# Local attention: row maxima and biases of two steps taken in one operation, with VectorE's order of work turned round

## What was changed

The four score banks become two tiles of two banks each. One reduction takes the maxima of steps s and s+1 over both banks, and one GpSimd instruction makes both biases; both are issued for even s only. ScalarE waits for the pair's bias. In VectorE's list the low half of s-1 now stands ahead of the maxima of s+2 (and s+3), where it stood behind them.

```diff
-        sc = [ph.ps(f"sc{x}", [P, 512]) for x in range(SB)]
+        sc2 = [ph.ps(f"sc{x}", [P, 2, 512]) for x in range(SB // 2)]
+        sc = [sc2[x // 2][:, x % 2, :] for x in range(SB)]
...
-                    act.wait_ge(bias_ready, s + 1)
+                    act.wait_ge(bias_ready, s // 2 + 1)
...
             def maxima(s):
-                dve.wait_ge(sc_ready, s + 1)
-                dve.tensor_reduce(neg_max[:, s % SB:s % SB + 1], sc[s % SB][:, 0:keys], AX.X, ALU.max,
+
+                dve.wait_ge(sc_ready, s + 2)
+                dve.tensor_reduce(neg_max[:, s % SB:s % SB + 2], sc2[s % SB // 2][:, :, 0:keys], AX.X, ALU.max,
                                   negate=True).then_inc(max_ready, 1)
...
-            for s in range(2):
-                maxima(s)
+            maxima(0)
             for s in range(STEPS + 4):
-                if s + 2 < STEPS:
-                    maxima(s + 2)
                 if 1 <= s <= STEPS:
                     low(s - 1)
+                if s + 2 < STEPS and s % 2 == 0:
+                    maxima(s + 2)
                 if s >= 6 and s % 4 == 2:
                     add_up(s // 4 - 1)
...
             def biases(s):
-                pool.wait_ge(max_ready, s + 1)
+                pool.wait_ge(max_ready, s // 2 + 1)
                 passed(pool, marker)
-                pool.tensor_scalar(bias[:, s % SB:s % SB + 1], neg_max[:, s % SB:s % SB + 1], exp_scale,
+                pool.tensor_scalar(bias[:, s % SB:s % SB + 2], neg_max[:, s % SB:s % SB + 2], exp_scale,
                                    math.log(PROB_SCALE), ALU.mult, ALU.add).then_inc(bias_ready, 1)
...
-            for s in range(2):
-                biases(s)
+            biases(0)
             for s in range(STEPS + 4):
-                if s + 2 < STEPS:
+                if s + 2 < STEPS and s % 2 == 0:
                     biases(s + 2)
```

## The computation

```python
attn = jnp.einsum("bnijd,bnijkd->bnijk", q, k_nb)         # q scaled by HD ** -0.5
attn = jax.nn.softmax(attn, axis=-1)                 # over the K*K neighbours
out = jnp.einsum('bnijk,bnijkd->bnijd', attn, v_nb)      # 8 heads of 32 channels
```

## Baseline

| | |
|---|---|
| time, median of 3 runs | 5199.66 us (5188.77 to 5206.85) |
| profiled execution: its time and its span | 5201.37 us, 5199.5 us |
| first and last start of a score matmul, l0 and l2 together | 229.7 and 2199.5 us |
| l0, 390 to 520 us: busy VectorE, ScalarE, TensorE | 130.00, 122.34, 123.87 us; granted clock 1.00 |
| l0, the same 130 us: ScalarE instructions | 314 |
| l2, 1930 to 2060 us: busy VectorE, ScalarE, TensorE | 123.00, 126.03, 114.74 us; granted clock 1.00 |
| l2, the same 130 us: ScalarE instructions | 412 |

### One profiled run, no edit

How to read it: one execution, slowest core, us unless ns; L and a number is a source line. 1 busy time by engine, 2 the same in 40 slices (tenths; PEclk the granted TensorE clock), 3 DMA queues, 4 the chain that set the end, 5 groups by cost and what they waited for, 6 DMA issues and landing times. The chain is left out here.

```text
span 5199.5 us, 135422 instructions
## 1 busy us (share of the span) xinstructions
PE 4538.5 (87%) x49113; PEld 2950.6 (57%) x49113; DVE 3860.0 (74%) x7312; ACT 3768.8 (72%) x5816; POOL 2448.8 (47%) x3042
## 2 busy tenths in 40 slices
PE   6799979996765788879767999999999999999997
PEld 4466646663533466656543566656665666566666
DVE  7799976663226789834356888888888888888883
ACT  5699954441216989956434799989998999899992
POOL 4433323330003634333145566666666666666664
PEclk9999989998777899989878899999999999999999
DMA  5666522116265567522267101010101010010106
GB/s 168 180 135 139 114 72 61 54 47 175 60 185 161 178 144 150 106 86 84 89 198 218 30 4 38 4 36 4 38 4 38 4 35 7 15 25 5 37 5 200
DMA packets 561524, 433.35 MB, mean 83 GB/s; under 512 B 226587, under 2 KB 542109, under 8 KB 549533
## 3 DMA queue, kind: packets, MB, share of 16 engines
q1 hardware_dynamic: 550173, 411.97, 30.8%
q10 hardware_dynamic: 11008, 16.78, 0.9%
HBM read 268.91 MB, written 159.74 MB: 82 GB/s over the span
## 5 line engine op out<-in xcount | busy, mean ns | idle before, releaser
L639 POOL TENSOR_TENSOR ga_p_lo<-ga_p,ga_p_hi 128x512 f16<-128x512 f32 x1281 | 1459.6, 1156 | 803.9 <-DVE ga_p_lo L800 745.5
L781 DVE TENSOR_REDUCE ga_part_max<-ga_mx 128x1 f32<-128x512 f32 x2096 | 1377.8, 686 | 173.0 <-PE ga_mx L655 162.6
L750 ACT ACTIVATE ga_p<-ga_st 128x1024 f32<-128x1024 f32 x1027 | 1051.0, 1023 | 245.2 <-PE ga_st L673 185.0
L753 ACT ACTIVATE ga_p_hi<-ga_st 128x1024 f16<-128x1024 f32 x1026 | 1045.6, 1019 | 0.7 <-issue 0.7
L655 PE MATMUL ga_mx<-ga_k_hh,ga_q_hl 128*128 128x512 f16 x2096 | 809.4, 386 | 66.9 <-DVE ga_part_max L781 43.1
L691 PE MATMUL ga_o_ps<-ga_v,ga_p_hi 128*128 128x65 f16 x8192 | 859.3, 193 | 6.9 <-issue 4.0
L693 PE MATMUL ga_o_ps<-ga_v,ga_p_hi 128*128 128x64 f16 x8192 | 861.3, 195 | 0.0
L695 PE MATMUL ga_o_ps<-ga_v,ga_p_lo 128*128 128x65 f16 x8192 | 856.7, 192 | 0.0
L691 PEld LDWEIGHTS ga_o_ps<-ga_v,ga_p_hi 128*128 128x128 f16 x8192 | 761.4, 96 | 97.5 <-issue 15.3
L693 PEld LDWEIGHTS ga_o_ps<-ga_v,ga_p_hi 128*128 128x128 f16 x8192 | 760.4, 97 | 58.6 <-issue 6.1
L671 PE MATMUL ga_st<-ga_q_hl,ga_k_hh 128*128 (+1 forms) x2054 | 781.8, 381 | 11.5 <-issue 10.4
(11 more groups left out here) (236 smaller groups left out, 8615.3 us busy)
## 6 DMA issues: line engine op xcount, KB each, us to landing
qk_local<-f_qks SPq DMA_DIRECT2D x128, 256.0 KB, 2.7
l_q<-qk_local SPq DMA_DIRECT2D x128, 256.0 KB, 5.1
l_k<-qk_local SPq DMA_DIRECT2D x128, 256.0 KB, 7.8
v_local<-f_vs SPq DMA_DIRECT2D x32, 520.0 KB, 3.6
att_local<-l_o SPq DMA_DIRECT2D x64, 256.0 KB
t_a<-att_local SPq DMA_DIRECT2D x32, 512.0 KB
x<-t_y SPq DMA_DIRECT2D x128, 128.0 KB
f_x<-x SPq DMA_DIRECT2D x32, 512.0 KB, 4.4
```

What stands on the lines that cost most here:

```text
L639: pool.tensor_tensor(p_lo[kp % RING][:, h, :], p32[kp % RING][:, h, :], p_hi[kp % RING][:, h, :], ALU.subtract).then_inc(low_pool, 1)
L750: act.activation(p32[kp % RING][:, :, :], st[kp % ST][:, :, :], ACT.Exp, scale=exp_scale)
L753: act.activation(p_hi[kp % RING][:, :, :], st[kp % ST][:, :, :], ACT.Exp, scale=exp_scale).then_inc(exp_done, 1)
L781: dve.tensor_reduce(part_max[:, k // KC, part:part + 1], mx[x][:, :], AX.X, ALU.max).then_inc(mx_read, 1)
```

## Forecast, written ahead of the run

The prediction took a two-step ring of waits, longer than any engine's own work, to bound both local attentions, adding 198 us and 145 us: 5200 + 343 = 5543 us, between 5470 and 5630.

## On the chip

The edit cost 6.3% of the run time.

The changed kernel takes 5529.15 us (median of four runs, 5520.72 to 5535.34) against 5201.76 us for the kernel before in the same comparison: ratio 1.0633, 95% interval 1.0619 to 1.0648. It is 327 us slower.

What follows compares the result with a forecast made beforehand.

Steps and rivals of the forecast that it cites:

- The ring: Both local attentions: maxima, bias, exp, high half, low half take 2.64 us (first) and 1.99 us (second) for two steps.
- the time after: Changed kernel's two local attentions: 675 us in the first and 509 us in the second, for 512 steps each.
- The sum: Whole kernel: 5200 + 343 = 5543 us, with chance 0.95 of being slower.
- the term for before: Local attentions in the kernel before: 477 us and 364 us, from 0.931 and 0.710 us a step in their middles.
- The lower granted clock: TensorE idling more could lower its granted clock and make the time longer than forecast; no size given.
- The new order closes the ring: VectorE's list, low half before next maxima: the ring spans two steps instead of three, costing 198 and 145 us more.
- The saving of the merged operation: VectorE's maxima: one reduction start-up fewer for every two steps, about 0.06 us a pair, lost in idle time.
- The way to the other side: VectorE's low half always ready early, no ring closed: only shorter reductions count, about 5169 us; chance of faster 0.03.

## Review

### Why the prediction was right, and where it was short

**The ring, and the time after: right.** The prediction said that with the low half of s-1 ahead of the maxima of s+2 a ring of maxima, bias, exponential, high half and low half closes within two steps, and that it is longer than the work of any engine. A ring here is a chain of waits that comes back to its own start. This one is the main cause of the 327 us. The timeline after has exactly these five instructions in a closed turn of 2.62 us in the first attention (2.64 was forecast). VectorE, full before, is busy for 93 of 130 us. Two runs bear it out. Turning the order round in the kernel before, with no other edit, cost 192 us. In the changed kernel one more bias instruction on GpSimd, which is idle most of the time, lengthened the ring from 2.62 to 2.87 us and the kernel by 124 us. The ring's length explains both attentions: 675 and 509 us were forecast, 672 and 512 were measured.

**The sum: 14 us high, in the term for before.** 5543 us were forecast and 5529 measured. The two attentions were put at 477 + 364 = 841 us before, from the pace in their middles; from first maxima to last sum they took 484 + 375 = 859. The term that was mis-sized is the pace of a stage taken from its middle and used for all of it. These are the first 101 us of the second attention, first in the kernel before and then in the changed one (stretch and its length in us; busy time and instructions of TensorE, weight loads, VectorE, ScalarE and GpSimd; granted clock, DMA share, GB/s):

```profile
1829.00:1880.00 51.00, 43.02 (x502) 32.36 (x501) 43.39 (x158) 44.43 (x143) 17.95 (x79) 0.90 0.61 137
1880.00:1930.00 50.00, 43.29 (x537) 32.51 (x536) 45.25 (x167) 46.08 (x150) 19.44 (x84) 0.96 0.65 139
...
2020.90:2071.00 50.10, 36.15 (x396) 24.65 (x394) 33.08 (x97) 33.85 (x111) 9.29 (x37) 0.94 0.57 127
2071.00:2122.00 51.00, 35.19 (x410) 23.60 (x408) 33.69 (x104) 35.07 (x117) 10.15 (x39) 1.00 0.40 86
```

From ScalarE's instructions, nine to four steps, the kernel before made 130 steps where the middle's pace would have made 142, about 9 us of the 18; its granted clock was 0.90 and 0.96. The changed kernel made 101 where its middle's pace makes 102, with 0.94 and 1.00. That fits a ring without TensorE in it, but no run parted the clock from the stage's start. The other 9 us lie elsewhere in the two stages. The lower granted clock that the prediction named as a danger did not come: over the whole program it was 0.942, against 0.941 before.

**"The new order closes the ring": only half of it.** The prediction blamed the order and took the merging of two steps into one operation as the part that saves. The runs show that the merging costs as much alone. With the merged maxima put back ahead of the low half, which undoes the order and keeps the pairing, the kernel still took 5397 us, 197 us over before. That order has a second ring of 2.39 us: the 0.80 us maxima hold up a low half, the turning two steps later (there are two turn banks) and the values of the low half's own step wait for it, scores stand behind both in TensorE's list, and the pair's maxima wait for both scores. A second bias instruction, worth 124 us in the changed kernel, costs 3 us there, which is within the noise, so this ring does not pass through the bias. Pairing only the biases in the kernel before, with VectorE's list untouched, cost 264 us. The costs of order and merging do not add up (192 and 197, but 327 for both), since they close different rings. The changed kernel has the ring of the order, made longer by the merged reduction: 2.29 us with the order alone, and 2.62 with the reduction of 0.79 in place of 0.47. An estimate from these durations and those of the second attention (0.52 in place of 0.33) is 192 + 82 + 49 = 323 us, against 327 measured.

**The saving of the merged operation: right, and lost.** 0.80 us was forecast for the merged reduction and 0.79 measured in the first attention, 0.53 and 0.52 in the second. With the merged reduction made by two side by side in the same place, the kernel took 23 us more, and the two attentions in the profiled executions 31 us more. So the operation does save 0.04 to 0.06 us a pair over 512 pairs (forecast 0.06), inside a ring that costs more than ten times as much. By the Trainium skill, "VectorE: DVE Perf Modes", section "The TRN2 errata — SBUF-src ops pay a fixed extra latency per instruction", a VectorE operation from PSUM takes 120 cycles and one for each element at 0.96 GHz; an estimate from it is 767 ns for 616 elements and 446 ns for 308. The trace has 790 and 469, the same difference for the 308 elements added (321 ns), with 23 ns more for each. By that rule alone a start-up of 125 ns would be saved for every pair. The trace has less, 0.86 - 0.79 = 0.07 us from the first start to the last end in the first attention, because the two single reductions overlap by 0.08 us.

**The way to the other side** (the low half always early, no ring, 5169 us) did not come about: in the changed kernel VectorE waited for the high half once in each of the 256 pairs of the first attention, 194 us in all.

The Trainium skill, "Perfetto Trace Analysis", section "Optimization Strategy", says that the same gap repeating on the engine that should be saturated can mean too few buffers. The trace agrees only in part. With the merged maxima put back ahead of the low half TensorE waits 0.68 us a pair for one of two turn banks, but the values next in its list need the same low half, so that more banks would help is not shown. In the changed kernel the repeating gap on VectorE, 0.89 us ahead of every second low half, comes from the lists: the order and the shared release.

### What to carry to other kernels

Before merging two steps of a pipelined loop into one operation, follow every ring through the engines' lists and count the steps that it spans: a turned order, merging or one shared release can take a step out of the span, and a ring divided by fewer steps can pass the busiest engine's own work. A saving on the busiest engine, here 0.04 to 0.06 us a pair, says nothing of that; the ring's length divided by its span does. Do it for each ring apart, as undoing one part of the change may only lay the next one open.

### What the runs showed of the hardware that was not expected

- Two GpSimd bias instructions in a row take 0.26 us from start to start, though each is 0.19 us long. The one added in the ring cost 0.25 us a turn, its start-to-start time and not its duration; on VectorE it is the other way round, 0.39 us from start to start for reductions of 0.47 us.
- A lower TensorE clock cost nothing that shows where TensorE is outside the ring. In the changed kernel with the bias instruction made twice the granted clock in a stretch of the second attention was 0.75:

```profile
2200.00:2330.00 130.00, 98.67 (x928) 70.34 (x928) 77.96 (x232) 80.83 (x261) 33.78 (x145) 0.75 0.47 100
```

  261 ScalarE instructions at nine to two pairs are 58 pairs in 130 us, 2.24 us each. The changed kernel has 294 in 130 us at a granted clock of 0.99, which is 1.99 us, and the second bias adds 0.25. The sum is the same 2.24.
